# Eight chained layers on one core: constant matmuls at the start, first scores ahead of the weight folds, and more filler matmuls in the 16-head attention

## The chip, the cores and the metric

The kernel runs on one core of a Trainium2 chip. The metric is the device time of one execution in microseconds; the median of three runs is given. TensorE is the matrix engine, DVE is VectorE, ACT is ScalarE, POOL is GpSimd, and SP issues the loads.

## What is computed

Four pairs of an attention and a mixture-of-experts layer work on `x`, 2 x 256 tokens of 128 features, all with a residual and a layer norm ahead. The context `ctx_768` is 2 x 512 tokens of 96 features.

```
x = x + _L0_xattn_ref(_layernorm(x), ctx_768, Wq, Wk, Wv, Wout, bout)   # 8 heads of 128
x = x + _L0_ffn_ref(_layernorm(x), ...)
...
x = x + _L2_ffn_ref(_layernorm(x), ...)
x = x + _L3_xattn_ref(_layernorm(x), ctx_768, Wq, bq, Wkv, bkv, Wo, bo) # 16 heads of 8
x = x + _L3_ffn_ref(_layernorm(x), ...)
```

The two that the change touches:

```
# L0: the heads attend over all 1024 context rows of both batches
sim = jnp.einsum('hid,hjd->hij', qh, kh) * SCALE
mean = jnp.mean(sim, axis=-1, keepdims=True)
sim = (sim - mean) * ATTN_MATRIX_SCALE + mean
attn = jax.nn.softmax(sim, axis=-1)
out = jnp.einsum('hij,hjd->hid', attn, vh)
...
# L3
att = jax.nn.softmax(jnp.einsum('blhd,bmhd->blmh', q, k) * scale, axis=2)
out = jnp.einsum('blmh,bmhd->blhd', att, v).reshape(b, l, d)
return jnp.einsum('bld,ed->ble', out, Wo) + bo
```

## The kernel before

Each engine has its own hand-written program; the order on an engine is the order in which the code is written, and the engines meet through semaphores (`wait_ge`). A wait holds everything behind it on its engine. The 512 tokens are four tiles of 128 (T = 4). PSUM has eight banks, `bank(0)` to `bank(7)`.

**The start and the first attention.** SP issues the loads one after the other. POOL builds the identity `ident` and its bf16 copy `identb`. DVE computes the layer norm's statistics, POOL the reciprocal roots, DVE the normalised rows `xn`; TensorE turns them (`ln_pe`, line 197) and ACT copies them to `xT` (line 207), two tiles at a time. The attention doesn't compute queries and keys. For each head the weights are folded: A = Wq Wk' (128 x 96) and M = Wv Wout (96 x 128). `fold_first_pe` folds head 0's A (line 262), `fold_A_pe` those of heads 1 to 3 and 4 to 7 (line 269), `fold_M_pe` the Ms (line 276). Head 0's query is A times xT, in two halves (lines 385 and 395); ACT scales and copies it to `T_head` (line 501); the scores of a tile are two matmuls of 512 columns (`l0_scores_pe`, line 303) into banks 0 and 1 or 2 and 3. DVE takes the row maximum (line 406), ACT the exponential (line 470), TensorE turns the probabilities (line 317), and DVE and ACT copy them out of banks 4 and 5. The products with the context follow (line 329). Heads run one after the other. `l0_free_a` and `l0_free_b` say that banks 4 and 5 are free.

Ahead of the first fold, seven matmuls of `identb` with itself are written (line 260), and two behind it (line 264); their result in bank 5 is never read. `warm_pe(b, count)` (line 189) is the general form of such a filler: `count` matmuls of `identb` with the first 512 columns of `pick5`, a bf16 table that POOL fills later, into bank `b`.

**The 16-head attention.** For a head, TensorE makes row scores of the four tiles in bf16 (`l6_row_scores_pe`, line 2036, banks 0 and 1 in turn), DVE takes each tile's row maximum (line 2166), POOL splits the maxima into bf16 parts, TensorE turns these (`l6_turn_pe`, line 2042, bank 2), and DVE copies them as extra rows into the query stack (`l6_rows_dve`, line 2170, counted by `l6_max_rows`). Then TensorE makes the scores again, transposed and with the maximum taken off (`l6_st_pe`, line 2051), ACT exponentiates them (line 2253), and TensorE multiplies with the values (`l6_pv_pe`, line 2061, bank 7). Row scores run two or three heads ahead of the rest. The loop over pairs begins at head 4; heads 0 to 3 are written out in `l6_pe` and `l6_early_head_pe`, in which `more` adds a third set of row scores:

```
            if more:
                for t in range(T):
                    l6_row_scores_pe(pe, h + 3, t)
```

A row score waits until DVE has read the bank that it writes (`l6_max`).

Of the kernel before, what the change touches and what calls it, by code (L numbers as in the profile page):

```python
# [64 lines left out]
def build(nc, i, out):  # L65
    with ExitStack() as ctx:
# [3 lines left out]
        def sem(name):  # L70
            return ctx.enter_context(nc.semaphore(name))
# [3 lines left out]
        def bank(b):  # L75
            return PS[:, b, :]
# [70 lines left out]
        def ln_count(n, piece=-1):  # L147

            return sum(len(ln_pieces(m)) for m in range(n)) + (len(ln_pieces(n)) if piece < 0 else piece + 1)
# [94 lines left out]
        l0_turned = sem("l0_turned")  # L244
        l0_free_a = sem("l0_free_a")
        l0_free_b = sem("l0_free_b")
        l0_mixed = sem("l0_mixed")
        l0_mixT = sem("l0_mixT")
        l0_headout = sem("l0_headout")
# [3 lines left out]

        FOLD_HEADS = ((1, 2, 3), (4, 5, 6, 7))

        def fold_first_pe(pe):

            pe.wait_ge(ident_done, 4)
            for _ in range(7):
                nc.tensor.matmul(bank(5), identb[:], identb[:].unsqueeze(1).broadcast_to([P, 4, P]), start=True, stop=True)  # L260
            pe.wait_ge(l0_first_loaded, 16 * 2)
            nc.tensor.matmul(bank(3)[:, 0:C], wqT[:, 0, :], wkT[:, 0, :], start=True, stop=True).then_inc(fold_turned, 1)
            for _ in range(2):
                nc.tensor.matmul(bank(5), identb[:], identb[:].unsqueeze(1).broadcast_to([P, 4, P]), start=True, stop=True)

        def fold_A_pe(pe, half):
            for h in FOLD_HEADS[half]:
                q = h % 4
                ins = nc.tensor.matmul(bank(4 + half)[:, q * P:q * P + C], wqT[:, h, :], wkT[:, h, :],
                                       start=True, stop=True)  # L270
            ins.then_inc(fold_turned, 1)
# [12 lines left out]
        def fold_A_copy(eng, copy, half, done):  # L284
            heads = slice(FOLD_HEADS[half][0], FOLD_HEADS[half][-1] + 1)
            eng.wait_ge(fold_turned, 2 + half)
            copy(A_all[:, heads, :], quarters(4 + half)[:, FOLD_HEADS[half][0] % 4:4, 0:C]).then_inc(done, 1)
# [92 lines left out]
            ins.then_inc(l0_headout, 1)  # L380

        def l0_pe(pe):
            pe.wait_ge(ln_xT, ln_count(0, 0))
            pe.wait_ge(l0_A, 1)
            nc.tensor.matmul(bank(6)[0:C, 0:N // 2], A_head[:], xT[:, 0:N // 2], start=True, stop=True).then_inc(l0_first_query, 1)
            pe.wait_ge(l0_qk_loaded, 16 * 2)
            fold_A_pe(pe, 0)
            ln_pe(pe, 0, None, 1)
            pe.wait_ge(ctx_loaded, 16)
            pe.wait_ge(l0_first_T, 1)  # L390
            l0_scores_pe(pe, 0)
            fold_A_pe(pe, 1)
            l0_scores_pe(pe, 1)
            pe.wait_ge(ln_xT, ln_count(0))
            nc.tensor.matmul(bank(7)[0:C, N // 2:N], A_head[:], xT[:, N // 2:N], start=True, stop=True).then_inc(l0_query, 1)
            pe.wait_ge(l0_loaded, 16 * 4)
            fold_M_pe(pe, 0)
            l0_head_pe(pe, 0, False)
            with pe.Fori(1, L0_LOOP) as h:
                l0_head_pe(pe, h, False)  # L400
            for h in range(L0_LOOP, H0):
                l0_head_pe(pe, h, h == H0 - 1)
# [50 lines left out]

        def l0_dve(dve, link):
            copy = nc.vector.tensor_copy
            fold_A_copy(dve, copy, 0, fold_dve)
            dve.sem_inc(l0_free_a, 1)
            l0_max_dve(dve, link, 0, 0)
            l0_max_dve(dve, link, 0, 1)
            l0_head_dve(dve, link, 0, False)  # L460
            with dve.Fori(1, L0_LOOP) as h:
                link.enter(h - 1, 1)
                l0_head_dve(dve, link, h, False)
            link.leave(L0_LOOP - 1)
            for h in range(L0_LOOP, H0):
                l0_head_dve(dve, link, h, h == H0 - 1)
# [36 lines left out]
        def l0_act(act):  # L503
            act.wait_ge(l0_first_query, 1)
            l0_T_act(act, 6, slice(0, N // 2)).then_inc(l0_first_T, 1)
            ln_act(act, 0, 1)
            fold_A_copy(act, act_copy, 1, fold_act)
            act.sem_inc(l0_free_b, 1)
            l0_exp_act(act, 0, 0)
            act.wait_ge(l0_query, 1)  # L510
            l0_T_act(act, 7, slice(N // 2, N)).then_inc(l0_T, 1)
            l0_exp_act(act, 0, 1)
            l0_head_act(act, 0, False)
            with act.Fori(1, L0_LOOP) as h:
                l0_head_act(act, h, False)
            for h in range(L0_LOOP, H0):
                l0_head_act(act, h, h == H0 - 1)
# [1554 lines left out]
        def l6_early_head_pe(pe, h, more):  # L2072

            l6_st_pe(pe, h, 0)
            l6_st_pe(pe, h, 1)
            l6_row_scores_pe(pe, h + 2, 0)
            l6_row_scores_pe(pe, h + 2, 1)
            pe.wait_ge(l6_value_head, h)
            pe.wait_ge(l6_probs, 2 * h)
            l6_pv_pe(pe, h - 1, 1 - h % 2, (0, 1, 2, 3))  # L2080
            l6_turn_pe(pe, h + 1)
            l6_row_scores_pe(pe, h + 2, 2)
            l6_row_scores_pe(pe, h + 2, 3)
            if more:
                for t in range(T):
                    l6_row_scores_pe(pe, h + 3, t)

        def l6_head_pe(pe, h, q, side, turn=True, rows=True, normed=True):
# [22 lines left out]
        def l6_pe(pe):  # L2111
            l6_query_pe(pe, 1)
            l6_first_pe(pe)
            pe.wait_ge(l6_k_stack, 16 * 11)
            pe.wait_ge(l6_copied[0], 1)
            l6_row_scores_pe(pe, 0, 0, free=False)
            l6_row_scores_pe(pe, 0, 1, free=False)
            warm_pe(5, 2)
            l6_row_scores_pe(pe, 0, 2)
            warm_pe(5, 2)  # L2120
            l6_row_scores_pe(pe, 0, 3)
            pe.wait_ge(l6_copied[1], 1)
            for t in range(T):
                warm_pe(5, 2)
                l6_row_scores_pe(pe, 1, t)
            l6_turn_pe(pe, 0)
            pe.wait_ge(l6_copied[0], 2)
            pe.wait_ge(l6_copied[1], 2)
            pe.wait_ge(l6_k_stack, 16 * 12)
            l6_st_pe(pe, 0, 0, first=True)  # L2130
            l6_st_pe(pe, 0, 1, first=True)
            l6_turn_pe(pe, 1)
            for t in range(T):
                l6_row_scores_pe(pe, 2, t)
            l6_early_head_pe(pe, 1, False)
            pe.wait_ge(l6_q_stack, 16 * 9)
            l6_early_head_pe(pe, 2, True)
            l6_head_pe(pe, 3, 1, 1)
            with pe.Fori(2, H6 // 2 - 2) as q:
                l6_head_pe(pe, 2 * q, q, 0)  # L2140
                l6_head_pe(pe, 2 * q + 1, q, 1)
            last = H6 // 2 - 1
            l6_head_pe(pe, H6 - 4, last - 1, 0)
            l6_head_pe(pe, H6 - 3, last - 1, 1, rows=False)
            l6_head_pe(pe, H6 - 2, last, 0, rows=False)
            l6_head_pe(pe, H6 - 1, last, 1, turn=False, rows=False)
            pe.wait_ge(l6_value_head, H6)
            pe.wait_ge(l6_probs, 2 * H6)
            l6_pv_pe(pe, H6 - 1, 1, (0, 1, 2, 3))
            pe.wait_ge(l6_o_norm, last)  # L2150
            l6_o_turn_pe(pe, last)
            pe.wait_ge(l6_o_norm, last + 1)
            for t in range(T):
                nc.tensor.transpose(bank(S6_BANK[t])[:, 0:P], o6_norm[:, t, :], ident[:]).then_inc(l6_o_turned, 1)
            for t in range(T):
                pe.wait_ge(l6_copied[t % 2], 2 + t // 2 + 1)
                ins = nc.tensor.matmul(bank(5)[:, t * P:(t + 1) * P], o6T[:, t * P:(t + 1) * P], wo6T[:], start=True, stop=True)
            ins.then_inc(l6_y, 1)
# [645 lines left out]
        @block.vector  # L2804
        def _(dve):
            link = Chain(dve, dve_chain)
            ln_dve(dve, link, 0)
            l0_dve(dve, link)
            l1_dve(dve, link)
            l2_dve(dve, link)  # L2810
            l3_dve(dve, link)
            l4_dve(dve, link)
            l5_router_dve(dve, link)
            l5_dve(dve, link)
            ln_stats_dve(dve, link, 6, 1)
            l6_parts_dve(dve, link, 0)
            ln_rows_dve(dve, 6, 1)
            l6_dve(dve, link)
            l7_numbers_dve(dve, link)
            l7_router_dve(dve, link)  # L2820
            l7_dve(dve)
# [58 lines left out]
```

## Time and profile before

| | |
|---|---|
| median of 3 runs | 519.89 us (519.53 to 519.96) |
| profiled execution | 518.04 us |
| its span, first to last instruction | 516.3 us |
| TensorE busy | 481.1 us, 93% of the span |
| DVE, ACT, POOL busy | 301.1, 185.4, 115.0 us |
| mean granted TensorE clock | 0.996 of full |
| chain that ended last | TensorE 80%, DVE 8%, ACT 3%, DMA 3% |

TensorE is busy nearly everywhere, so the places where it isn't, or where it runs at a lower clock, are to be read closely. A full-rate clock is 1.00 (2.4 GHz), the lower level is 0.50 (1.2 GHz). The end of a matmul is modelled in the trace, and its duration includes the time in the pipeline, so that back-to-back matmuls overlap; the distance between starts says how fast they go.

### The profile page before, as it was taken

How to read it: one execution, taken by the hardware profiler on the slowest of the kernel's cores; microseconds unless marked ns; L12 is line 12 of the kernel's file. 1: busy time of each engine (PE TensorE's matmuls, PEld its weight loads, DVE VectorE, ACT ScalarE, POOL GpSimd, SP SyncE). 2: the span in 40 equal slices, each digit the busy share in tenths (PEclk: the TensorE clock that was granted, in tenths of full speed). 3: DMA queues.
4: the chain of work that ended last, by engine and by line, in shares of the span. 5: the costliest groups of instructions: out<-in, count | busy, mean ns of one | idle time of the engine just before them, and what ended most of it. 6: DMA issues, size and time to landing. Idle time of an engine off the chain costs nothing.

```text
span 516.3 us, 7811 instructions
## 1 busy us (share of the span) xinstructions
PE 481.1 (93%) x2712; PEld 312.9 (61%) x2712; DVE 301.1 (58%) x744; ACT 185.4 (36%) x363; POOL 115.0 (22%) x234
## 2 busy tenths in 40 slices
PE   7999999999999988898888899999789999999996
PEld 3666666666666545344554655687345555468996
DVE  3534546766556866786668432367776776365442
ACT  2534434434534544534432200120143445234331
POOL 2737300000000432661203380002122222120000
PEclk9999999999999999999999999999998999999999
DMA  8950000000000075000000095551360000003330
GB/s 265 337 164 0 1 3 0 1 0 1 0 1 1 1 214 148 0 0 2 0 1 0 23 311 95 69 80 36 44 133 18 0 0 1 1 1 124 123 123 20
DMA packets 24587, 30.24 MB, mean 59 GB/s; under 512 B 5179, under 2 KB 15995, under 8 KB 24299
## 3 DMA queue, kind: packets, MB, share of 16 engines
q1 hardware_dynamic: 24555, 29.82, 21.6%
q8 instruction: 19, 0.31, 0.3%
q14 instruction: 13, 0.11, 0.1%
HBM read 25.00 MB, written 0.29 MB: 49 GB/s over the span
## 4 chain that ended last, share of the span: by engine, by line
PE 80%; DVE 8%; ACT 3%; DMA 3%; issue 2%; SPq 1%; POOL 1%; DVEq 0%; ACTq 0%; POOLq 0%
PE PS L329 11%; PE PS L303 10%; PE PS L1668 10%; PE PS L317 5%; PE PS L2061 5%; PE PS L2493 4%; PE PS L961 3%; PE PS L189 3%; PE PS L2051 2%; PE PS L2036 2%; DMA room<-weight_room 2%; PE PS L794 2%; PE PS L1499 2%; PE PS L2505 1%; PE PS L2468 1%
## 5 line engine op out<-in xcount | busy, mean ns | idle before, releaser
L298 ACT ACTIVATE room<-PS 128x512 f32<-128x512 f32 (+8 forms) x105 | 48.7, 476 | 118.1 <-PE PS L1668 29.2
L406 DVE TENSOR_REDUCE neg_max<-PS 128x1 f32<-128x1024 f32 x32 | 39.2, 1224 | 44.4 <-PE PS L303 44.2
L303 PE MATMUL PS<-ctxT,room 96*128 96x512 f32 x128 | 60.3, 593 | 0.0
L1668 PE MATMUL PS<-weight_room,room 128*128 128x384 f32 (+1 forms) x256 | 58.5, 383 | 0.9 <-DVE room L1722 0.9
L329 PE MATMUL PS<-room,ctx_rows 128*96 128x256 f32 x256 | 57.9, 379 | 0.2 <-ACT room L298 0.2
L470 ACT ACTIVATE room<-PS,neg_max 128x1024 f32<-128x1024 f32 x32 | 35.6, 1113 | 53.7 <-DVE neg_max L406 53.7
L329 PEld LDWEIGHTS PS<-room,ctx_rows 128*96 128x96 f32 x256 | 41.2, 163 | 15.8 <-issue 3.5
L1668 PEld LDWEIGHTS PS<-weight_room,room 128*128 128x128 f32 x256 | 39.3, 191 | 17.6 <-DVE room L1722 1.8
L2166 DVE TENSOR_REDUCE max<-PS 128x1 f32<-128x512 f32 x64 | 40.9, 685 | 5.9 <-PE PS L2036 5.5
L2253 ACT ACTIVATE room<-PS 128x1024 f32<-128x1024 f32 x32 | 31.0, 1021 | 32.6 <-PE PS L2051 32.6
L317 PEld LDWEIGHTS PS<-ident,room 128*128 128x128 f32 x256 | 29.6, 141 | 10.4 <-issue 7.7
L189 PE MATMUL PS<-pick,identb 128*128 128x512 bf16 x140 | 35.6, 379 | 0.1
L411 DVE COPY room<-PS 128x512 f32<-128x512 f32 x32 | 21.9, 685 | 20.5 <-PE PS L317 20.1
L317 PE MATMUL PS<-ident,room 128*128 128x128 f32 x256 | 33.3, 273 | 0.2 <-ACT room L470 0.2
L303 PEld LDWEIGHTS PS<-ctxT,room 96*128 96x128 f32 x128 | 22.6, 190 | 16.1 <-issue 15.4
L2061 PE MATMUL PS<-room,value_head 128*32 128x256 f32 x256 | 31.1, 386 | 0.0
L961 PE MATMUL PS<-room,xT 128*128 128x512 f32 x64 | 29.0, 598 | 2.0 <-DVE room L1050 2.0
L183 POOL TENSOR_SCALAR rstd<-moments 128x2 f32<-128x2 f32 x16 | 4.0, 251 | 111.6 <-DVE moments L161 111.5
L2036 PE MATMUL PS<-room 72*128 72x512 bf16 (+1 forms) x64 | 21.9, 391 | 3.5 <-DVE max L2166 2.9
L2061 PEld LDWEIGHTS PS<-room,value_head 128*32 128x32 f32 x256 | 13.6, 111 | 13.8 <-issue 4.3
L961 PEld LDWEIGHTS PS<-room,xT 128*128 128x128 f32 x64 | 11.7, 191 | 15.6 <-issue 9.3
L2493 PE MATMUL PS<-room,weight_room 128*128 128x160 f32 x128 | 19.4, 305 | 1.3 <-ACT room L298 1.3
(369 smaller groups left out, 758.0 us busy)
## 6 DMA issues: line engine op xcount, KB each, us to landing
weight_room<-in_L_ffn_W SPq DMA_DIRECT2D x24, 256.0 KB, 3.1
room<-comb_dram SPq DMA_DIRECT2D x10, 256.0 KB, 5.0
room<-room SPq DMA_DIRECT2D x9, 256.0 KB
room<-in_L_W_b SPq DMA_DIRECT2D x1, 2048.0 KB, 10.5
room<-in_L_W_first SPq DMA_DIRECT2D x1, 2048.0 KB, 16.3
wide<-comb_dram SPq DMA_DIRECT2D x4, 256.0 KB, 6.2
room<-weight_room SPq DMA_DIRECT2D x9, 96.0 KB
room<-comb5T SPq DMA_DIRECT2D x1, 768.0 KB
```

Of the source, the lines that this page charges most:

```text
L189: nc.tensor.matmul(bank(b), identb[:], pick5[:, 0:4, :], start=True, stop=True)
L298: return nc.scalar.activation(dst, src, ACT.Copy)
L303: ins = nc.tensor.matmul(bank(2 * (t % 2) + half), T_head[:, t * P:(t + 1) * P], ctxT[:, half * 512:(half + 1) * 512], start=True, stop=True)
L317: ins = nc.tensor.transpose(bank(4 + half)[:, q * P:(q + 1) * P], probs[:, t % 2, k * P:(k + 1) * P], ident[:])
L329: ins = nc.tensor.matmul(bank(6)[0:C, cols], ctx_rows[:, k, :], probsT[:, k, cols], start=(k == 0), stop=(k == MT - 1))
L406: nc.vector.tensor_reduce(neg_max[:, t:t + 1], PS[:, 2 * (t % 2):2 * (t % 2) + 2, :], mybir.AxisListType.XY, ALU.max, negate=True).then_in ...
L470: nc.scalar.activation(probs[:, t % 2, :].rearrange("p (b k) -> p b k", b=2), PS[:, 2 * (t % 2):2 * (t % 2) + 2, :], ACT.Exp, bias=neg_max ...
L961: nc.tensor.matmul(bank(i % 4), xT[:, t * P:(t + 1) * P], w1T[:, e, :], start=True, stop=True).then_inc(l3_hidden, 1)
L1668: ins = nc.tensor.matmul(bank(2 * half + q)[:, 0:width], scaled[:, n % 2, k * K5 + q * P:k * K5 + (q + 1) * P], w[:, e, :], start=(e == 0) ...
L2061: ins = nc.tensor.matmul(bank(7)[rows, 0:K5], value_head[:, side, 4 * b + k, :], probs6[:, side, b, k * K5:(k + 1) * K5], start=(k == 0), ...
L2166: nc.vector.tensor_reduce(max6[:, side, t:t + 1], bank(t % 2), X, ALU.max).then_inc(l6_max, 1)
L2493: ins = nc.tensor.matmul(bank(2 * p + half)[:, c * CAP7:(c + 1) * CAP7], w[slot][:, chunk:chunk + P], x7T, start=True, stop=True)
```

## The change

A memset by DVE of `pick5`'s first 512 columns is put ahead of all else on DVE. TensorE waits for it with a new semaphore, `warm_rows`, and runs eleven matmuls of these zeros in place of the seven of `identb`; the wait for POOL's identity stands behind them. The two fillers behind the first fold become `warm_pe`. Head 0's first scores stand ahead of the folds of A for heads 1 to 7, as do the transposes of the last two tiles; one filler is put ahead of the query and one ahead of the first scores. On DVE the first maximum stands ahead of its copy of the folds, on ACT the first exponential ahead of its. Two waits for these copies are put ahead of head 0. In the 16-head attention thirteen fillers are added, and a wait for DVE's copy of the turned maxima.

```
+        def warm_rows_dve(dve):
+            nc.vector.memset(pick5[:, 0:4, :], 0.0).then_inc(warm_rows, 1)
         def fold_first_pe(pe):
+            pe.wait_ge(warm_rows, 1)
+            for _ in range(11):
+                nc.tensor.matmul(bank(5), pick5[:, 0, :], pick5[:, 0:4, :], start=True, stop=True)
             pe.wait_ge(ident_done, 4)
-            for _ in range(7):
-                nc.tensor.matmul(bank(5), identb[:], identb[:].unsqueeze(1).broadcast_to([P, 4, P]), start=True, stop=True)
             pe.wait_ge(l0_first_loaded, 16 * 2)
...
-            for _ in range(2):
-                nc.tensor.matmul(bank(5), identb[:], identb[:].unsqueeze(1).broadcast_to([P, 4, P]), start=True, stop=True)
+            warm_pe(5, 2)
...
         def l0_pe(pe):
+            warm_pe(5, 1)
...
-            pe.wait_ge(l0_qk_loaded, 16 * 2)
-            fold_A_pe(pe, 0)
             ln_pe(pe, 0, None, 1)
+            warm_pe(5, 1)
             pe.wait_ge(ctx_loaded, 16)
             pe.wait_ge(l0_first_T, 1)
             l0_scores_pe(pe, 0)
+            pe.wait_ge(l0_qk_loaded, 16 * 2)
+            fold_A_pe(pe, 0)
             fold_A_pe(pe, 1)
             l0_scores_pe(pe, 1)
...
             fold_M_pe(pe, 0)
+            pe.wait_ge(fold_dve, 1)
+            pe.wait_ge(fold_act, 1)
             l0_head_pe(pe, 0, False)
...
         def l0_dve(dve, link):
+            l0_max_dve(dve, link, 0, 0)
             fold_A_copy(dve, copy, 0, fold_dve)
             dve.sem_inc(l0_free_a, 1)
-            l0_max_dve(dve, link, 0, 0)
...
+            l0_exp_act(act, 0, 0)
             fold_A_copy(act, act_copy, 1, fold_act)
             act.sem_inc(l0_free_b, 1)
-            l0_exp_act(act, 0, 0)
...
             if more:
+                pe.wait_ge(l6_max_rows, h + 2)
                 for t in range(T):
+                    warm_pe(2, (1, 2, 1, 1)[t])
                     l6_row_scores_pe(pe, h + 3, t)
...
             l6_turn_pe(pe, 0)
+            warm_pe(7, 4)
...
             for t in range(T):
                 l6_row_scores_pe(pe, 2, t)
+                warm_pe(7, (0, 3, 1, 0)[t])
```

TensorE's row at the start of the program, before (`room` holds the weights and T_head, `pick` is pick5):

```order
L260 MATMUL PS<-identb 128x512 x7
L262 MATMUL PS<-room 128x96
L264 MATMUL PS<-identb 128x512 x2
L197 MATMUL PS<-ident,xn 128x128 x2
L385 MATMUL PS<-xT,A_head 96x256
L269 MATMUL PS<-room 128x96 x3
L197 MATMUL PS<-ident,xn 128x128 x2
L303 MATMUL PS<-ctxT,room 128x512 x2
L269 MATMUL PS<-room 128x96 x4
L303 MATMUL PS<-ctxT,room 128x512 x2
```

and with the change (lines are those of the changed kernel):

```order
L264 MATMUL PS<-pick 128x512 x11
L267 MATMUL PS<-room 128x96
L189 MATMUL PS<-pick,identb 128x512 x2
L197 MATMUL PS<-ident,xn 128x128 x2
L189 MATMUL PS<-pick,identb 128x512
L390 MATMUL PS<-xT,A_head 96x256
L197 MATMUL PS<-ident,xn 128x128 x2
L189 MATMUL PS<-pick,identb 128x512
L307 MATMUL PS<-ctxT,room 128x512 x2
L273 MATMUL PS<-room 128x96 x7
L307 MATMUL PS<-ctxT,room 128x512 x2
```

The three folds that stood ahead of the first scores now stand behind them, with the other four.

TensorE's row in `l6_early_head_pe` for head 2, before: the values' product of head 1, the turned maxima of head 3, the last two row scores of head 4 and the four of head 5 as one entry of six, then head 3's scores:

```order
L2061 MATMUL PS<-room,value_head 32x256 x8
L2042 MATMUL PS<-identb,weight_room 128x128 x4
L2036 MATMUL PS<-room 128x512 x6
L2051 MATMUL PS<-room 128x256 x8
L2042 MATMUL PS<-identb,weight_room 128x128 x4
```

and with the change:

```order
L2069 MATMUL PS<-room,value_head 32x256 x8
L2050 MATMUL PS<-identb,weight_room 128x128 x4
L2044 MATMUL PS<-room 128x512 x2
L189 MATMUL PS<-pick,identb 128x512
L2044 MATMUL PS<-room 128x512
L189 MATMUL PS<-pick,identb 128x512 x2
L2044 MATMUL PS<-room 128x512
L189 MATMUL PS<-pick,identb 128x512
L2044 MATMUL PS<-room 128x512
L189 MATMUL PS<-pick,identb 128x512
L2044 MATMUL PS<-room 128x512
L2059 MATMUL PS<-room 128x256 x8
```

Five fillers now stand among head 5's row scores; nothing else moved here.

## Rows read from the trace of the kernel before

**Rows 1.** The page: TensorE's granted clock in 40 slices, in tenths

```profile
PEclk9999999999999999999999999999998999999999
```

**Rows 2.** Timeline, first 16 us: start, duration, engine, line, out<-in, count, [idle before <-releaser]

```profile
0.80 1.28 ACT L298 ACT_TABLE_LOAD   x1 [0.80 <-PEq L2871]
...
2.20 3.17 PE L260 MATMUL PS<-identb 128*128 128x512 bf16 x7 [2.20 <-POOL identb L138]
...
5.22 0.74 PE L262 MATMUL PS<-room 128*128 128x96 f32 x2
...
6.53 0.60 DVE L168 TENSOR_SCALAR xn<-x,moments,rstd 128x128 f32<-128x128 f32 x2 [0.40 <-POOL rstd L184]
6.61 0.38 PE L197 MATMUL PS<-ident,xn 128*128 128x128 f32 x2
...
7.03 0.38 ACT L207 ACTIVATE xT<-PS 128x256 f32<-128x256 f32 x1 [0.78 <-PE PS L197]
...
7.46 0.67 PE L385 MATMUL PS<-xT,A_head 128*96 128x256 f32 x2 [0.47 <-ACT xT L207]
...
8.17 0.38 ACT L501 ACTIVATE room<-PS 96x256 f32<-96x256 f32 x1 [0.76 <-PE PS L385]
...
8.94 0.91 PE L269 MATMUL PS<-room 128*128 128x96 f32 x6 [0.80 <-DMA room<-in_L_WkT]
...
9.90 1.88 PE L303 MATMUL PS<-ctxT,room 96*128 96x512 f32 x4
...
15.54 1.04 PE L317 MATMUL PS<-ident,room 128*128 128x128 f32 x8
```

**Rows 3.** Fillers by line: ns min/median/max, first and last start; then by groups, 371:394

```profile
L260 PE MATMUL PS<-identb x7: 607/634/635, 2.2 to 4.7; 128*128 128x512 bf16 x7
...
L264 PE MATMUL PS<-identb x2: 588/611/634, 5.8 to 6.2; 128*128 128x512 bf16 x2
...
L189 PE MATMUL PS<-pick,identb 128*128 128x512 bf16 x5 | 1.6, 378 | 0.0
```

**Rows 4.** Loads of the first 30 us: KB each, median us from issue to landing

```profile
ctxT<-in_ctxT SPq DMA_DIRECT2D x1, 384.0 KB, 4.8
...
bout<-in_L_xattn_bout SPq DMA_DIRECT2D x1, 64.0 KB, 7.1
```

**Rows 5.** The chain that ended last, 0 to 40 us: start, us, what

```profile
11.78 0.87 PE PS L269 x8
...
21.76 0.49 issue
```

**Rows 6.** Windows: length, busy us by engine, then granted clock, DMA share, GB/s

```profile
385.50:388.60 3.10, 1.62 (x6) 0.45 (x5) 3.07 (x6) 0.00 (x0) 1.00 (x5) 1.00 0.80 240
388.60:392.30 3.70, 3.70 (x19) 2.00 (x19) 2.43 (x5) 1.94 (x2) 0.84 (x4) 0.54 0.00 0
```

**Rows 7.** Timeline of the 16-head attention's first heads, columns as in rows 2

```profile
373.90 1.03 PE L2051 MATMUL PS<-room 99*128 99x256 bf16 x8 [1.11 <-DVE room L2170]
...
376.41 0.39 PE L2036 MATMUL PS<-room 72*128 72x512 bf16 x1 [0.81 <-DVE max L2166]
...
385.80 3.73 DVE L2166 TENSOR_REDUCE max<-PS 128x1 f32<-128x512 f32 x6
...
386.55 0.39 PE L2036 MATMUL PS<-room 72*128 72x512 bf16 x1 [0.81 <-DVE max L2166]
...
387.15 0.39 PE L2036 MATMUL PS<-room 72*128 72x512 bf16 x1 [0.21 <-DVE max L2166]
...
388.62 1.65 PE L2051 MATMUL PS<-room 99*128 99x256 bf16 x8
...
394.43 1.04 PE L2051 MATMUL PS<-room 99*128 x8
...
398.67 1.04 PE L2051 MATMUL PS<-room 99*128 x8
...
402.96 1.14 PE L2051 MATMUL PS<-room 99*128 x8
```

More of the change, by code:

```diff
@@ L246, in build @@
         l0_free_b = sem("l0_free_b")
+        warm_rows = sem("warm_rows")
         l0_mixed = sem("l0_mixed")
@@ L254, in build, with warm_rows_dve @@
         FOLD_HEADS = ((1, 2, 3), (4, 5, 6, 7))
+        def warm_rows_dve(dve):
+            nc.vector.memset(pick5[:, 0:4, :], 0.0).then_inc(warm_rows, 1)
         def fold_first_pe(pe):
+            pe.wait_ge(warm_rows, 1)
+            for _ in range(11):
+                nc.tensor.matmul(bank(5), pick5[:, 0, :], pick5[:, 0:4, :], start=True, stop=True)
             pe.wait_ge(ident_done, 4)
-            for _ in range(7):
-                nc.tensor.matmul(bank(5), identb[:], identb[:].unsqueeze(1).broadcast_to([P, 4, P]), start=True, stop=True)
             pe.wait_ge(l0_first_loaded, 16 * 2)
             nc.tensor.matmul(bank(3)[:, 0:C], wqT[:, 0, :], wkT[:, 0, :], start=True, stop=True).then_inc(fold_turned, 1)
-            for _ in range(2):
-                nc.tensor.matmul(bank(5), identb[:], identb[:].unsqueeze(1).broadcast_to([P, 4, P]), start=True, stop=True)
+            warm_pe(5, 2)
         def fold_A_pe(pe, half):
@@ L382, in l0_pe @@
         def l0_pe(pe):
+            warm_pe(5, 1)
             pe.wait_ge(ln_xT, ln_count(0, 0))
@@ L385, in l0_pe @@
             nc.tensor.matmul(bank(6)[0:C, 0:N // 2], A_head[:], xT[:, 0:N // 2], start=True, stop=True).then_inc(l0_first_query, 1)
-            pe.wait_ge(l0_qk_loaded, 16 * 2)
-            fold_A_pe(pe, 0)
             ln_pe(pe, 0, None, 1)
+            warm_pe(5, 1)
             pe.wait_ge(ctx_loaded, 16)
@@ L391, in l0_pe @@
             l0_scores_pe(pe, 0)
+            pe.wait_ge(l0_qk_loaded, 16 * 2)
+            fold_A_pe(pe, 0)
             fold_A_pe(pe, 1)
@@ L397, in l0_pe @@
             fold_M_pe(pe, 0)
+            pe.wait_ge(fold_dve, 1)
+            pe.wait_ge(fold_act, 1)
             l0_head_pe(pe, 0, False)
@@ L455, in l0_dve @@
             copy = nc.vector.tensor_copy
+            l0_max_dve(dve, link, 0, 0)
             fold_A_copy(dve, copy, 0, fold_dve)
             dve.sem_inc(l0_free_a, 1)
-            l0_max_dve(dve, link, 0, 0)
             l0_max_dve(dve, link, 0, 1)
@@ L506, in l0_act @@
             ln_act(act, 0, 1)
+            l0_exp_act(act, 0, 0)
             fold_A_copy(act, act_copy, 1, fold_act)
             act.sem_inc(l0_free_b, 1)
-            l0_exp_act(act, 0, 0)
             act.wait_ge(l0_query, 1)
@@ L2084, in l6_early_head_pe @@
             if more:
+                pe.wait_ge(l6_max_rows, h + 2)
                 for t in range(T):
+                    warm_pe(2, (1, 2, 1, 1)[t])
                     l6_row_scores_pe(pe, h + 3, t)
@@ L2126, in l6_pe @@
             l6_turn_pe(pe, 0)
+            warm_pe(7, 4)
             pe.wait_ge(l6_copied[0], 2)
@@ L2134, in l6_pe @@
                 l6_row_scores_pe(pe, 2, t)
+                warm_pe(7, (0, 3, 1, 0)[t])
             l6_early_head_pe(pe, 1, False)
@@ L2806, in _ @@
             link = Chain(dve, dve_chain)
+            warm_rows_dve(dve)
             ln_dve(dve, link, 0)
```

## The prediction, made before the changed kernel had run

> **What bounds the kernel now.** I read first the page's clock line, then the first 16 us in order of time, then the chain of work that ended last, and then the only stretch in which the granted clock falls. The chain is TensorE's for 80% of the span, so a microsecond taken out of TensorE's row of work while nothing else waits comes off the end. The clock line reads nine tenths or more in every slice but one [rows 1]. In the first slice it can't be taken at its word: the seven 512-column bf16 matmuls at 2.20 last 607 to 635 ns and start 0.42 us apart ((3.17 - 0.63) / 6), which is 512 columns at 1.2 GHz, while the same shape lasts 378 ns in the 16-head attention [rows 2, 3]. The second of the next pair (it starts at 6.2) lasts 588 ns, the first 634, and what starts at 6.61 runs at full rate. So the clock rose at about 6.6 us, 4.4 us after TensorE's first instruction.
>
> **The prologue before.** TensorE is held by three things in turn: the seven matmuls wait for GpSimd's identity (2.20); the first fold waits for its weights (5.22); then two filler matmuls at the low clock hold the first two transposes until 6.61. From there a chain of handovers runs: xT copied at 7.03, the query at 7.46, its copy 8.17 to 8.55 on ScalarE. That is when the first scores could start, and they start at 9.90: TensorE's program has three folds ahead of them that wait for the rest of Wk, landed at 8.94, with 0.80 us of idle, and two transposes [rows 2]. From 8.94 to 21.76 TensorE has no gap, and afterwards only one of 0.49 us before head 1's query [rows 5], so what TensorE saves ahead of 15.54, where head 0's first turn starts, is kept.
>
> **The change in the prologue, step by step.** (1) DVE's memset can start when the other engines start, at 0.80 [rows 2]; DVE has nothing else to do until x has landed. No row has this memset; nearby ones of this size on GpSimd and DVE take 0.2 to 0.5 us, so the first matmul of constants starts between 1.0 and 1.4; I take 1.15. (2) The clock rose 4.4 us after the first matmul before. The same from 1.15 gives 5.55. Ten matmuls of 0.427 end at 5.42, the eleventh at about 5.75. The first fold was released at 5.22, so it is now 0.5 late; A_head, copied from 6.00 before, is copied at about 6.15. (3) The two fillers behind it now run at the high clock, 0.43 for both, and the transposes start at about 6.4 instead of 6.61. xT's copy starts at 6.8, the query at 7.2, its copy at 7.9 to 8.3. (4) The extra filler ahead of the query (0.22) lies in the wait for xT, the one behind the other transposes in the wait for that copy (rows of tiles 2 and 3 are ready at 7.13): both cost nothing; without their cover it would be 0.22 each. (5) The first scores now start at about 8.3; ctxT landed at 2.31 + 4.8 = 7.1 [rows 4], so it is not waited for. (6) From the scores' start to head 0's turn took 15.54 - 9.90 = 5.64 before. Three folds move into this stretch: four cost 0.87 [rows 5], three 0.65. So the turn starts at 8.3 + 5.64 + 0.65 = 14.6: **0.9 us earlier**.
>
> What could take it back on the way: the folds for M wait for four loads, the last of them bout, landed at 5.91 + 7.1 = 13.0 [rows 4]. They started 0.87 before the turn, at 14.67, and would now start at 13.75, so 0.7 is to spare. The two waits moved ahead of head 0 are for DVE's and ScalarE's copies of A. ScalarE's now stands behind the first exponential: scores end at 10.2, DVE's maximum takes 1.23, ScalarE's exponential and its sum 1.3, the copy 0.5: 13.3, and TensorE comes there at 14.6. DVE's copy is over by 12.5. GpSimd copies head 1's A after the query as before. ScalarE's second xT copy, from 10.10, moves to 8.3 and is waited for only by the second half of the query.
>
> Bounds of the 0.9. If the clock doesn't rise earlier than before (6.6), the eleven matmuls end at 5.85, the fold and two fillers run at the low clock to about 7.0, the transposes start 0.4 later than before, the scores at 8.95, and the turn at 15.25: 0.3 gained. If it rises well before 5, the fold starts at 5.22, the transposes wait only for the normalised rows (6.13), the scores start at 8.0 and the gain is 1.2.
>
> The Trainium skill, "TensorE: Matmul & The Clock Gate", Part 1, warns that the number of slow matmuls at a kernel's start changes from run to run (it tells of 6, 11 and 14 for one kernel); this trace has 8 or 9 and is a single execution. By that, 6 would put the rise near 3.7 and the gain at the 1.2, and 14 at the 0.3; the sum keeps 0.9.
>
> **The change in the attention.** The granted clock is at half between about 388.9 and 392.3; the window of 388.6 to 392.3 has 0.54 on average [rows 6]. Just before, from 385.5 to 388.6, TensorE is busy for 1.62 of 3.1 us: four row-score matmuls, each waiting for one of DVE's maxima (six in a row, 0.62 apart) [rows 6, 7]. What it cost: head 3 takes from 388.62 to 394.43, 5.81 us; head 5, the same side of a pair at full clock, from 398.67 to 402.96, 4.29 us. The difference is 1.52 us; TensorE is busy for all of the stretch, 3.70 of 3.70 us, so the time is on the path. Five of the thirteen fillers that I count here (4 + 4 + 5, not 14) go exactly between those row scores. Each takes 0.22, and the idle ahead of the four is 0.81, 0.21 and, in two more rows like the second, 0.26 and 0.21: one filler fits ahead of the first, two (0.43) between starts 386.55 and 387.15, where 0.22 is the score's own time, overrun by 0.05, and one each fits ahead of the others. The added wait, for DVE's copy of the turned maxima, which stands ahead of the six maxima that begin at 385.80, is over long before the first of these scores starts at 386.55; only they are queued behind it. I expect the fall to go: +0.05 - 1.52 = **-1.5 us**. The other eight fillers, for heads 0 and 2's scores, lie in idle of 1.11 us (four, 0.86) and of 0.81 us (three) and once more like the 0.21 above (one) [rows 7]; they cost nothing, and bring nothing in this execution since the clock is full there. If the cover were gone they would cost 1.7.
>
> Does the fall answer to the fillers? The row shows no idle longer than 0.81 us before it, only many short ones. The same page, "A second HAM failure mode", describes this kind: short idles between groups of matmuls, after which the clock swings to half. Its section "HAM oscillation" speaks of one long wait instead; by it this fall would have another cause and the fillers here would be worth +0.05, the sum -0.9 + 0.05. The trace has only the first kind, so I keep the 1.5, with a chance for the other.
>
> **Sum.** -0.9 - 1.5 = -2.4 us. Against the profiled execution: 518.04 (span 516.3 and 1.7 around it) becomes 515.6. The measured median is 1.85 above that execution; I don't know from what (one more fall of the clock would be the right size), and take the difference over: 519.89 - 2.4 = 517.5.
>
> **Rivals.** (A) Both gains, -1.8 to -2.9: 517.0 to 518.1; chance 0.60. (B) Only the prologue gains, since the fall stays, or moves to another thin stretch, or wasn't in the executions that were timed: -0.9, 519.0 (518.7 to 519.6); 0.16. For it: the fall is seen in one execution, and the earlier prologue shifts everything behind it by 0.9. (C) Only the attention gains, the prologue nothing since the constants hold up the first fold: -1.5, 518.4; 0.07. (D) The timed executions have a second fall, which explains part of the 1.85 and goes too by the other eight fillers: -3.9, 516.0; 0.08. (E) Slower: matmuls of zeros don't lift the clock. Before, the early fillers multiplied the identity by itself; now the eleven and all fillers of the prologue stream only zeros. Then the clock rises 4.4 us after real work becomes dense, 9.0 + 4.4 = 13.4, and the 4.4 us up to there do the work of 2.2: +2.2 - 0.3 = +1.9 in the prologue. With a fall in the attention that isn't cured or wasn't there, 521.8; with the attention's gain, 520.3. It decides from the point where the low clock lasts past about 9.6, beyond which it costs more than the reordering saves. Against it: the fillers at 358 to 372 stream a matrix that is nearly all zeros, and the clock holds there. 0.05. (F) Nothing moves, as the thirteen stand where the clock is already full and the prologue's gain is lost at a load: 519.9; 0.04.
>
> **How the numbers follow.** The likeliest is A, 517.5. The range 516.4 to 519.2 holds A, most of B and C, and half of D. A measurement of this kernel can tell about 0.2%, 1.04 us, from no change. Faster by that: A, C, D, 0.75, less the part of A and C that ends short of it, 0.73. Same: B, F, part of E, 0.23. Slower: E's other part and small falls elsewhere, 0.04.
>
> **What would show it.** Right: the eleven matmuls start near 1.1 and the last of them lasts under 0.6 us; first scores at 8.0 to 8.9 and head 0's first turn at 14.3 to 15.2; no low clock between 380 and 400, and heads 3 to 4 in 4.3 us, not 5.8. Wrong: matmuls at the low clock after 7 us (E), the folds for M waiting for a load, a fall of the clock elsewhere, or row scores of head 5 more than 0.65 apart.

## The result, and the profile after

The changed kernel takes 516.24 us in the median of 8 executions (515.78 to 516.68), the kernel before 519.92 (517.75 to 523.28, 8 executions); the ratio is 0.9913, 95% interval 0.989 to 0.9936. That is 3.7 us, where 2.4 was forecast, and below the range (516.4 to 519.2) by 0.2 us. The two profiled executions differ by much less: 518.04 and 516.31 us, spans of 516.3 and 514.6. The two numbers have to be explained apart: 1.7 us between the traces, 3.7 between the medians.

The page of the changed kernel: TensorE's busy time, and the granted clock in 40 slices, which was one slice short of full before [rows 1]:

```profile
PE 483.6 (94%) x2731; PEld 313.5 (61%) x2731; DVE 301.2 (59%) x745; ACT 185.3 (36%) x363; POOL 115.0 (22%) x234
...
PEclk9999999999999999999999999999999999999999
```

The timeline of its first 16 us answers to [rows 2]:

```profile
0.93 0.27 DVE L258 MEMSET pick<- 128x256 uint32 x1 [0.93 <-PEq L2884]
...
1.26 4.64 PE L264 MATMUL PS<-pick 128*128 128x512 bf16 x11 [1.26 <-DVE pick L258]
...
5.73 0.43 PE L267 MATMUL PS<-room 128*128 128x96 f32 x2
...
6.43 0.38 PE L197 MATMUL PS<-ident,xn 128*128 128x128 f32 x2
...
6.85 0.38 ACT L207 ACTIVATE xT<-PS 128x256 f32<-128x256 f32 x1 [0.40 <-PE PS L197]
...
7.29 0.67 PE L390 MATMUL PS<-xT,A_head 128*96 128x256 f32 x2 [0.26 <-ACT xT L207]
...
8.52 1.95 PE L307 MATMUL PS<-ctxT,room 96*128 96x512 f32 x4
...
10.31 1.70 PE L273 MATMUL PS<-room 128*128 128x96 f32 x14
...
14.90 1.04 PE L321 MATMUL PS<-ident,room 128*128 128x128 f32 x8
```

The constants by line (ns min/median/max), which answer to [rows 3]: the last of the eleven lasts 400 ns, most of those before it 634, so the clock rose near 5.5:

```profile
L264 PE MATMUL PS<-pick x11: 400/634/634, 1.3 to 5.5; 128*128 128x512 bf16 x11
```

Head 0's first turn starts at 14.90, 0.64 us earlier than before. In the attention, the windows at full clock and the timeline answer to [rows 6, 7]; in the window TensorE is now busy for 2.58 of 3 us, and head 3 takes 387.98 to 392.17, 4.19 us, where it took 5.81:

```profile
385.00:388.00 3.00, 2.58 (x11) 0.78 (x11) 2.97 (x6) 0.00 (x0) 1.00 (x5) 1.00 0.58 171
388.00:392.00 4.00, 4.00 (x35) 2.35 (x34) 2.67 (x6) 1.94 (x2) 1.08 (x5) 1.00 0.02 6
```

```profile
385.91 0.39 PE L2044 MATMUL PS<-room 72*128 72x512 bf16 x1 [0.33 <-DVE max L2178]
386.14 0.60 PE L189 MATMUL PS<-pick,identb 128*128 128x512 bf16 x2
386.57 0.38 PE L2044 MATMUL PS<-room 72*128 72x512 bf16 x1
...
387.98 1.04 PE L2059 MATMUL PS<-room 99*128 99x256 bf16 x8
...
392.17 1.04 PE L2059 MATMUL PS<-room 99*128 x8
```

With the matmuls of the two traces laid side by side, the changed one runs 0.64 us ahead from the first turn to 388 us, 2.26 ahead after head 3, and 1.70 ahead from 496.7 us on. So 0.64 comes from the prologue, 1.62 from the attention, and 0.56 is given back in the last mixture-of-experts layer, nearly all of it in one wait of 0.50 us that the trace of before doesn't have:

```profile
496.73 2.41 PE L2505 MATMUL PS<-room,weight_room 128*128 128x160 f32 x16 [0.50 <-DMA weight_room<-in_L_ffn_W]
```

### The profile page after: what moved, and what is told of

Its sections match the earlier page's. It is cut to its first block, busy times and chain, and to the rows that moved or that the text cites. A ratio compares the mean times of both kernels' runs of the same rounds, so it can differ in the third digit from the quotient of the medians.

```text
span 514.6 us, 7852 instructions
## 1 busy us (share of the span) xinstructions
PE 483.6 (94%) x2731; PEld 313.5 (61%) x2731; DVE 301.2 (59%) x745; ACT 185.3 (36%) x363; POOL 115.0 (22%) x234
## 4 chain that ended last, share of the span: by engine, by line
PE 82%; DVE 9%; ACT 3%; issue 3%; DMA 1%; POOL 1%; SPq 0%; DVEq 0%; ACTq 0%; POOLq 0%
PE PS L333 11%; PE PS L307 10%; PE PS L1676 10%; PE PS L2069 6%; PE PS L321 5%; PE PS L2505 3%; PE PS L969 3%; PE PS L189 3%; PE PS L2044 3%; PE PS L2059 3%; PE PS L802 2%; PE PS L1507 2%; PE PS L2517 1%; DVE max L2178 1%; PE PS L374 1%
## 5 line engine op out<-in xcount | busy, mean ns | idle before, releaser
L189 PE MATMUL PS<-pick,identb 128*128 128x512 bf16 x157 | 40.9, 379 | 0.2
L189 PEld LDWEIGHTS PS<-pick,identb 128*128 128x128 bf16 x157 | 15.2, 100 | 12.8 <-DVE room L2182 0.6
```

What stands on the lines that cost most here:

```text
L189: nc.tensor.matmul(bank(b), identb[:], pick5[:, 0:4, :], start=True, stop=True)
```

## Experiments

The theory formed from the spread of the two kernels (0.9 us against 5.5 us) is that executions of the kernel before lose different amounts of TensorE's clock, that the profiled one is among the lucky ones, and that the change removes nearly all of this loss. Its rivals: the spread has another cause (loads), or one part of the change does it all. For each execution its mean granted clock was recorded. With 0.993 the clock is at half for about 7 us. The mean doesn't see the time before the first rise: an execution with a slow prologue can read 1.0 (one at 519.47 us does, shown below), and only a trace's matmul durations show it.

This table counts the executions of each kernel by mean clock. "Before" is the kernel before as it ran beside the experiments. Each ratio is to the executions of before on the same chip, whose medians lie between 519.6 and 521.2 us, so rows taken on different chips compare better by ratio than by time.

| kernel | executions | median us | 0.999 to 1.0 | 0.995 to 0.997 | 0.993 and less | ratio to before (95%) |
|---|---|---|---|---|---|---|
| before | 86 | 519.95 | 7 | 12 | 67 |  |
| changed (8 and 12) | 20 | 516.24 and 516.50 | 20 | 0 | 0 | 0.9913 (0.989-0.9936), 0.993 (0.9905-0.9956) |
| prologue alone | 6 | 518.76 | 0 | 2 | 4 | 0.9962 (0.9936-0.9988) |
| attention alone | 6 | 519.60 | 4 | 0 | 2 | 0.9967 (0.9935-0.9998) |
| attention alone, again | 12 | 517.28 | 10 | 2 | 0 | 0.996 (0.9931-0.9989) |
| changed, five fillers | 6 | 517.66 | 3 | 1 | 2 | 0.9937 (0.9906-0.9969) |
| changed, eight fillers | 12 | 518.35 | 4 | 3 | 5 | 0.9963 (0.9933-0.9993) |
| changed, new order, old start | 12 | 516.81 | 12 | 0 | 0 | 0.9946 (0.9919-0.9974) |
| changed, old order, new start | 12 | 516.77 | 11 | 1 | 0 | 0.9931 (0.9904-0.9959) |
| changed, nine constants | 12 | 516.71 | 12 | 0 | 0 | 0.9931 (0.9906-0.9955) |
| before, no seven | 12 | 522.01 | 0 | 0 | 12 | 1.0039 (1.0013-1.0064) |

The 86 executions of before fall into steps of its mean clock: 7 at 0.999 with a median of 516.3 us, 12 at 0.996 with 518.3, 49 at 0.992 to 0.993 with 519.9, 8 at 0.989 to 0.990 with 521.2, and 10 at 0.986 to 0.987 with 523.3. The clock goes with the time, and the typical execution has about twice the low clock of the profiled one. It isn't all: two of the seven at 0.999 took 519.35 and 519.51 us, where the other five took 516.1 to 516.3.

**The kernel before, unchanged.** No edit.

> The kernel before, unchanged, timed for the clock and span of each of its executions. Theory (the clock): the kernel before differs from execution to execution by whole falls of TensorE's clock, so its executions lie some 1.5 us apart in groups, from about 516 to 521 us, and the mean granted clock of the slower ones is lower (about 0.996 with one fall, 0.992 with two). Rival (loads): its executions differ by waits for loads, and the clock doesn't go with the time. Rival (level): its executions are all alike at 519.9 and only the profiled one was quick.

Measured: 520.02 us (519.41 to 520.17, six executions, all 0.992 or 0.993). Its trace, windows and then timeline (columns as in [rows 6, 7]):

```profile
389.00:392.50 3.50, 3.50 (x17) 1.92 (x17) 2.06 (x5) 1.94 (x2) 0.81 (x4) 0.52 0.00 0
392.50:396.00 3.50, 3.50 (x18) 1.46 (x15) 0.63 (x2) 0.00 (x0) 0.13 (x2) 0.51 0.00 0
```

```profile
389.06 1.83 PE L2051 MATMUL PS<-room 99*128 99x256 bf16 x8
...
392.09 3.63 PE L2061 MATMUL PS<-room,value_head 128*32 128x256 f32 x16
...
396.49 1.04 PE L2051 MATMUL PS<-room 99*128 x8
```

The same fall, behind the same four row scores, lasts from 389 to 396 instead of to 392.3. Head 3 takes 7.43 us, where the changed kernel's trace has 4.19, so this fall costs 3.2 us, twice the 1.62 of the profiled execution of before. These six executions alone are all alike, as the third rival says (a level 1.85 us higher for another reason), but their low mean clock and the fall in the trace give the reason, and the grouping that the theory expects shows in the 86 executions above. The low clock of the median execution is one fall twice as long here, and not two falls.

**The prologue alone.** The thirteen fillers and their wait are left out of the changed kernel:

```
-                pe.wait_ge(l6_max_rows, h + 2)
...
-                    warm_pe(2, (1, 2, 1, 1)[t])
...
-            warm_pe(7, 4)
...
-                warm_pe(7, (0, 3, 1, 0)[t])
```

> The changed kernel without its thirteen new fillers and without their wait in the 16-head attention: the prologue's part alone. Theory (the clock): 0.64 us less than before from the prologue, and the falls in the attention's first heads stay, so about 519.3 us with as wide a spread as before, several executions with a clock under 0.998. Rival (the prologue does it all, by moving the later stages against the clock's control): 516.2 us and as narrow as the changed kernel.

Measured: 518.76 us (518.39 to 520.24), no execution at full clock. In its trace the low clock stands elsewhere: behind head 2's row scores, where the profile of before had kept it. Windows, then timeline:

```profile
378.90:382.30 3.40, 3.40 (x16) 1.24 (x16) 1.18 (x2) 1.10 (x2) 0.44 (x3) 0.50 0.17 22
```

```profile
376.60 0.39 PE L2044 MATMUL PS<-room 72*128 72x512 bf16 x1 [0.81 <-DVE max L2174]
377.20 0.39 PE L2044 MATMUL PS<-room 72*128 72x512 bf16 x1 [0.21 <-DVE max L2174]
...
378.83 3.60 PE L2069 MATMUL PS<-room,value_head 128*32 128x256 f32 x16
```

The values' product takes 3.60 us instead of 1.92. So there are two thin stretches, each with a fall in one trace and none in another: here the row scores of head 5, with the same idle of 0.81, 0.21, 0.26 and 0.21 us ahead of them, are followed by full clock. What decides which of them loses it isn't shown. The rival that the prologue does it all is out. The time is 1.3 us below that of the unchanged kernel on the same chip, where 0.64 was expected; why it is more, the one trace doesn't show.

**The attention alone.** The kernel before with the thirteen fillers and their wait (the lines above, added).

> The kernel before with the thirteen fillers and their wait in the 16-head attention: the attention's part alone. Theory (the clock): the spread of the kernel before goes, the mean clock is 0.999 or more in all executions, and the time is 0.64 us above the changed kernel's, 516.9 us. Rival (prologue): near 519.3 us, still wide.

Measured: 519.60 us (517.03 to 521.58), four of six at a mean clock of 1.0, two at 0.992 and 0.993. The expected 516.9 and the narrow spread failed. The trace is one of the four and has full clock in the attention, but a prologue like that of a later run, shown there.

**Five fillers only.** The changed kernel without `warm_pe(7, 4)` and `warm_pe(7, (0, 3, 1, 0)[t])`.

> The changed kernel with only the five fillers among head 5's row scores; the eight for heads 0 and 2 are left out. Theory (a second fall): head 2's thin stretch, which kept its clock in the profile of before, loses it in other executions, so this lies between: about 517 to 518 us, with some executions 1 to 2 us above the rest at a lower clock. Rival (the five do it all): 516.2 us, as narrow as the changed kernel.

Measured: 517.66 us (516.02 to 519.65): three executions at full clock (516.0 to 516.7), three with 0.996 or 0.992 (518.6 to 519.7). As the theory said; the five don't do it alone. The trace is of one at full clock, so that the other three lost it behind head 2's row scores wasn't seen.

**Eight fillers only.** The changed kernel without the five among head 5's row scores, and their wait.

> The changed kernel with the eight fillers for heads 0 and 2 alone; the five among head 5's row scores are out. Theory (two thin stretches): the fall at 388 us stays in most executions, mean clock 0.996, 1.5 to 1.7 us above the changed kernel, 518.0 us; since the eight hold the stretch at 374 to 377, none or few at 0.993. Rival (one stretch of six maxima is all): 519.2 us as with no filler at all, mostly 0.993.

Measured: 518.35 us (515.77 to 520.07): four at full clock, three at 0.995 to 0.996, five at 0.993. The median is as expected, the five at 0.993 weren't: a fall behind head 5's row scores that lasts 6.8 us, as in the unchanged kernel's trace, is enough for them, but the trace taken here has full clock and doesn't show it. Each set of fillers leaves half or more of the executions with a loss; both sets together, with the new prologue, none of 20. The wait that goes in with the five wasn't tried without them; in the changed kernel's trace the row score behind it starts at 385.91, 0.64 earlier than before, like all around it, so it held no row score up.

**New order, old start.**

```
             pe.wait_ge(warm_rows, 1)
-            for _ in range(11):
-                nc.tensor.matmul(bank(5), pick5[:, 0, :], pick5[:, 0:4, :], start=True, stop=True)
             pe.wait_ge(ident_done, 4)
+            for _ in range(7):
+                nc.tensor.matmul(bank(5), identb[:], identb[:].unsqueeze(1).broadcast_to([P, 4, P]), start=True, stop=True)
```

> The changed kernel with the start of the kernel before: seven matmuls of the identity after GpSimd's copy in place of the eleven of zeros. The new order, the two small fillers and the thirteen in the attention stay. Theory (a late rise): the attention-only kernel's profile had the clock rise at 13.8 us instead of 6.6, as TensorE's work is thin from 5.2 to 8.9; the new order and its fillers close most of these gaps but the work starts 1 us later, so mostly as the changed kernel (516.2 to 516.8) with now and then an execution 2 to 3 us above it. Rival (the early start does nothing of its own): 516.2 us and narrow.

**Old order, new start.**

```
         def l0_pe(pe):
-            warm_pe(5, 1)
...
+            pe.wait_ge(l0_qk_loaded, 16 * 2)
+            fold_A_pe(pe, 0)
             ln_pe(pe, 0, None, 1)
-            warm_pe(5, 1)
             pe.wait_ge(ctx_loaded, 16)
             pe.wait_ge(l0_first_T, 1)
             l0_scores_pe(pe, 0)
-            pe.wait_ge(l0_qk_loaded, 16 * 2)
-            fold_A_pe(pe, 0)
             fold_A_pe(pe, 1)
```

DVE's and ScalarE's copies are put back to their old places as well, and the two waits ahead of head 0 are taken out.

> The changed kernel with the old order in the prologue: the folds for heads 1 to 3 and their wait for Wk stand ahead of the first scores again. The eleven matmuls and the thirteen fillers stay. Theory (a late rise): the clock rises between 5.5 and 6.9 in all executions because TensorE is busy from 1.3 on, so the time is narrow and 0.65 to 1.0 us above the changed kernel, 517.0 us. Rival (the order keeps the clock): as wide as the attention-only kernel, 517 to 521 us.

**The changed kernel beside them.** No edit.

> The changed kernel as it is, on the same chip as the three others. All theories: 516.2 us, narrow (515.7 to 516.7), mean clock 1.0 in all executions. If the narrow result was luck of one chip, some executions here show 0.993 to 0.996 and 517.5 us or more.

Measured, on one chip: new order with old start 516.81 us (515.87 to 518.73), old order with new start 516.77 (516.42 to 518.56), changed 516.50 (515.81 to 517.66). With the thirteen fillers in place, either half of the prologue's change brings a median within 0.3 us of the whole change, which is less than these spreads can tell. Old order with new start was as narrow as expected in ten of its twelve executions (516.42 to 516.86), and 0.3 us above the changed kernel, not 0.65 to 1.0. The changed kernel isn't quite as narrow as expected: three of its twelve lie at 516.9 to 517.7, at full clock. New order with old start has four executions at 517.5 to 518.7 with full mean clocks, 1 to 2 us above the changed kernel where 2 to 3 was expected, but its trace is a quick one, so that these are late rises wasn't seen.

**Without the seven matmuls.** `range(7)` becomes `range(0)` in the kernel before.

> The kernel before without its seven matmuls at the start; TensorE's first instruction is the first fold. This prices the late rise. Theory (a late rise): the clock rises at 10 us or later in every execution, the median is 2 to 3 us above the kernel before, 522 to 524 us, and the first turn of head 0 starts near 18 us instead of 15.5. Rival (the rise in the prologue hardly matters, the loads bound it): within 0.5 us of the kernel before.

Measured: 522.01 us (521.2 to 523.27), 2.1 above before. The first matmul of the scores starts at 10.67, 0.8 later than before, and runs partly at the low clock:

```profile
10.67 2.77 PE L303 MATMUL PS<-ctxT,room 96*128 96x512 f32 x4
13.28 1.03 PE L269 MATMUL PS<-room 128*128 128x96 f32 x8
```

1.88 us in [rows 2], 2.77 here. The rise lies near 12.5, and the first turn comes about 1.7 us late. The rise matters, as the theory says; the first turn near 18 was too late a guess.

**More traces.** A second set of executions of the attention-only kernel, three single traces of it and one of the kernel before:

> The attention-only kernel once more, for more executions of it and another trace: the first six had a mean clock of 1.0 four times and 0.992 to 0.993 twice, although all thirteen fillers stand in the attention. Theory (lost in the prologue): the thirteen fillers cure the attention in all executions and what is left is lost before 15 us, a clock that rises late (13.8 us in the trace) or rises and falls again while TensorE waits for xT and Wk; the trace shows full clock from 15 us on, the spans lie between 515.2 and about 518.5. Rival (lost in the attention): the trace or the clock means show low clock between 370 and 400 us, 0.993 in a third of the executions.

> The kernel before, one more trace. Theory: one or two stretches of low clock between 375 and 396 us, 3.4 or 6.8 us in all, and a first rise somewhere between 5 and 14 us; its time is 516.3 + 1.6 for each 3.4 us of low clock after the prologue, + up to 3 for a late rise. Rival: time lost where the clock is full, in waits for loads.

> The attention-only kernel, a third trace, for where an execution of it loses its clock. Theory (lost in the prologue): full clock from 15 us to the last matmul. Rival (lost in the attention): a low stretch between 370 and 400 us.

> The attention-only kernel, a fourth trace. Theory (lost in the prologue): whatever it loses lies before 15 us. Rival (lost in the attention): a low stretch between 370 and 400 us.

> The attention-only kernel, a fifth trace. Theory (lost in the prologue): whatever it loses lies before 15 us. Rival (lost in the attention): a low stretch between 370 and 400 us.

Measured: the attention-only kernel 517.28 us in the median of twelve (516.07 to 518.63), and 516.27, 519.47 and 516.26 in the single traces; the kernel before 519.29. The attention-only trace at 519.47 has a mean clock of 1.0 and is 3.2 us slower than the other two. Its prologue tells why:

```profile
5.93 0.74 PE L262 MATMUL PS<-room 128*128 128x96 f32 x2 [0.56 <-DMA room<-in_L_WkT]
...
8.43 1.17 PE L385 MATMUL PS<-xT,A_head 128*96 128x256 f32 x2 [0.47 <-ACT xT L207]
...
11.28 3.34 PE L303 MATMUL PS<-ctxT,room 96*128 96x512 f32 x4
14.46 1.03 PE L269 MATMUL PS<-room 128*128 128x96 f32 x8
```

The query takes 1.17 us instead of 0.67 and the scores 3.34 instead of 1.88: the clock is at the low level until about 14.2. At the first turn of head 0 this trace is 2.8 us behind the profile of before, of which at most 0.7 is a later load of the first Wk (the fold starts at 5.93 instead of 5.22). The trace of the kernel before shows a milder case, scores of 2.19 us and a rise near 11.5, and then the fall in the attention:

```profile
390.30:393.80 3.50, 3.50 (x20) 1.72 (x19) 2.18 (x4) 1.94 (x2) 0.85 (x4) 0.51 0.00 0
```

Of eight traces with the old start and old order (before, unchanged, before again, and five attention-only), five have the rise between 5.3 and 6.9, and three at 11.5 to 14.2; these three are 1.2, 2.6 and 2.8 us behind the profile of before at its 15.5 us. The eight traces of kernels with the new start, the new order, or both have it between 4.5 and 6.9. The theory that the attention-only kernel loses its time in the prologue is shown for this trace and the first one (3.19 us for the same scores). Where its four executions with a mean clock of 0.992 to 0.997 lost theirs was caught by no trace and stays open.

**Nine constants.** `range(11)` becomes `range(9)` in the changed kernel.

> The changed kernel with nine matmuls of zeros at the start instead of eleven, so that they end at about 5.1 and the first fold starts at 5.22 as soon as its weights land. Theory (eleven hold the fold): where the clock rises before 6 the scores start up to 0.4 us earlier, 516.0 us; a little wider if TensorE's short idle at 5.1 lets the rise slip. Rival (eleven are needed): several executions 1 to 3 us above the rest with a late rise.

Measured: 516.71 us (515.86 to 518.02): six at 515.9 to 516.4, six at 517.1 to 518.0, all at full clock. No gain can be told. In its trace the matmuls of constants no longer hold the first fold, the load does:

```profile
6.50 0.43 PE L267 MATMUL PS<-room 128*128 128x96 f32 x2 [1.22 <-DMA room<-in_L_WkT]
```

That load landed at 6.4 here, at 5.2 in the profile of before, and at 5.6 in the changed kernel's, where the eleven held the fold by only 0.1 us. Its clock didn't suffer from the 1.22 us of idle. The execution traced is one of the slower six (517.60), and its trace shows why without the clock: head 0's first turn starts 0.77 us later than in the changed kernel's trace, and TensorE waits 0.68 us for a load of expert weights near 485. So loads spread the times too, by about 1 us. Whether eleven guard against something that nine don't is not settled.

**The 0.56 us given back.** All seventeen traces can be compared at the loads of expert weights between 480 and 500 us. In the nine of kernels without any of the prologue's change TensorE waits less than 0.1 us for them. In seven of the eight others there is a longer wait: 0.3 to 0.5 us near 496 in the changed kernel's two traces and the one with eight fillers, and 0.2 to 0.7 us for another expert's load, near 484 to 486, in four. In the changed kernel's two traces and the one with eight fillers the load, issued at 491.3 to 491.6, took 5.1 to 5.3 us to land; in a trace of the attention-only kernel, issued at 491.8, it took 3.2, and TensorE went on at once:

```profile
496.65 2.03 PE L2497 MATMUL PS<-room,weight_room 128*128 128x160 f32 x13
```

So an attention-only execution that loses no clock reaches a span of 514.4 to 514.5 us, the same as the changed kernel's 514.4 to 514.6. The changed kernel is 0.2 to 0.5 us ahead of it until the wait and then loses that. The kernel before tells the same: the five of its executions at 516.1 to 516.3 took what the changed kernel takes. So where no clock is lost, the prologue's change brings nothing at the end of the program, and nearly all of the 3.7 us is clock that the typical execution of before loses. What it can bring is an early rise in executions that had a late one. Why this load is slower in the changed kernel isn't known.

## Why the prediction missed

**The bound.** TensorE's row, with the clock as what changes its pace: right up to 496 us. What TensorE saved before 15 us was still there at 388 us, to 0.02 us.

**The prologue, -0.9 forecast, -0.64 measured between the traces.** The mechanism was right and the size off by 0.26. The matmuls of constants started at 1.26, not 1.15; the rise came at 5.5 as forecast; the query started at 7.29, not 7.2; the scores at 8.52, not 8.3, as ScalarE's copy ended at 8.38 and the first score started 0.14 behind it; and from the scores to the first turn it took 6.38 us, not 6.29. The load of bout and the copies of A held nothing up, as forecast.

**The attention, -1.5 forecast, -1.62 measured between the traces.** Right, with its cause: the clock at half went, and the fillers cost nothing (the four row scores of head 5 to head 3's scores took 2.07 us before and after). The 0.1 is the yardstick: head 3 at full clock takes 4.19 us, not head 5's 4.29. The Trainium skill's "HAM oscillation" section in "TensorE: Matmul & The Clock Gate" tells of one long wait between bursts of matmuls. Here there was none: after TensorE's first instruction its longest idle in the whole trace of before is 1.40 us, and 0.81 us between 375 us and the fall. The runs speak for short idles as the cause: a mean clock of 0.993 or less in 67 of 86 executions of before and four of six with the prologue alone, in none of 20 of the changed kernel. The Trainium skill's "A second HAM failure mode", in the same page, describes frequent short idles with a clock that swings, which agrees with the waits of 0.21 to 0.81 us [rows 7]. With the old prologue and all thirteen fillers, four of 21 executions still lose some clock, so none of 20 holds for the fillers and the new prologue together.

**Given back, 0 forecast, +0.56 measured.** The sum had no term for a load that is needed late in the program.

Between the traces the sum was off by these three: 1.7 measured against 2.4.

**The step that failed** is the last of the sum: "take the difference over: 519.89 - 2.4". The 1.85 us between the profiled execution and the median were a known gap, of the size of one more fall, and they were carried unchanged to the other side. The median execution of before has a mean clock of 0.993, not 0.996: in the unchanged kernel's trace the fall in the attention lasts 6.8 us and costs 3.2, not 1.5. With the 0.64 that is 3.9, less 0.56 given back 3.3; late rises in the prologue, in three of eight traces, are the only other loss of clock that a trace showed, and can make up the rest of the 3.7, which is an estimate and not shown. Rival D, a second loss in the timed executions, was the nearest (516.0), with a chance of 0.08. Its wording was half right: in the unchanged trace it is the same fall lasting longer, in the prologue-only trace one behind head 2, which the eight other fillers stand against. The step "bring nothing in this execution" was true of that execution and wrong for the time: without the eight, three of six executions lose clock.

Rival E (zeros don't lift the clock) is refuted by the eleventh matmul's 400 ns. Rival B (the fall stays or moves) is what the prologue alone does.

## What to carry to other kernels

Where a trace shows a short fall of TensorE's clock behind a thin stretch, look at the clock and time of several executions before pricing it: one trace is one draw, and other thin stretches that kept their clock in it may lose it in the next. If the profiled execution is quicker than the median, find what the median has on top, and ask whether the change removes that as well. Fillers in thin stretches are worth their place even where the trace at hand shows full clock, as long as each fits into the idle ahead of the next real instruction.

## What the runs showed of the hardware

A fall of the clock in the attention lasted 3.4 us in three of these traces (before, before again, prologue alone) and 6.8 us in two (unchanged, without the seven), and mean clocks of executions lie on steps of 0.003 to 0.004. The same kernel's first rise came at 6.6, 11.5 and 6.8 us in three executions of before. An idle of 1.22 us at 5.3 us in the nine-constants trace didn't delay or undo the rise at 5.4, whereas idle times of 0.2 to 0.6 us at the same place in the old prologue went with rises at 11.5 to 14.2 in three traces; in a fourth, with the first fold at 5.79, the rise came at 6.8. The first Wk slice, 48 KB, issued at 1.84 us in all seventeen traces, landed between 5.1 and 6.4 us; where it landed at 6.4, head 0's first turn came 0.77 us later than in the changed kernel's trace. Matmuls of zeros alone went before the rise at 5.5 us in the changed kernel's trace.
